# Turning the probabilities of two self attentions on VectorE, with a reordered first cross attention

## The chip, the cores and the metric

One core of one Trainium2 chip runs the kernel. The time is the device time of one execution in microseconds, and the lower the better. The engines are named as the profile names them: PE is TensorE's matmul (PEld its weight load), DVE is VectorE, ACT is ScalarE, POOL is GpSimd and SP is SyncE, which here only issues DMAs.

## What is computed

A two layer transformer over 32 batches of 32 tokens with 128 features, all in float32. Each layer has a cross attention to a context of 257 positions per batch, a self attention inside each batch of 32 tokens, and a mixture of eight experts. The change touches the first cross attention, both self attentions, and the place of a matrix exponential (a Taylor series by Horner's rule) that the first mixture needs much later.

The two self attentions have 16 heads of 8 features. Cut to what matters:

```python
# layer 0 ("c" in the kernel)
q, k, v = split_heads(layernorm(x) @ w_qkv + b_qkv)
attn = softmax(einsum('bhnd,bhmd->bhnm', q, k) * 8**-0.5)
x = x + einsum('bhnm,bhmd->bhnd', attn, v) @ w_proj + b_proj
# layer 1 ("f"): q, k, v each come out of softmax(h @ K.T) @ V,
# the scores are masked causally, and the projection is of the same kind
```

## The kernel before, in words

The 1024 tokens lie as 8 tiles of 128 partitions (four batches of 32 each), in two groups of four tiles. The stages follow one another and are called b (first cross attention), c (first self attention), d (first mixture), e (second cross attention), f (second self attention with its following feed-forward), g (second mixture). Each engine has its own instruction list, written out by hand in order; semaphores are the only link between engines, so an instruction that waits holds up everything behind it on its engine. PSUM is eight banks; group g owns banks 4g to 4g+3, reached as `group_bank(g, k)`.

A self attention (helpers `pe_self_attention`, `dve_self_attention`, `act_self_attention`, and four POOL helpers) works like this. The keys are spread by head with a mask (`keys_by_head`, L500, on DVE for half of group 0 and on POOL for the rest). PE makes the scores (L773) in tiles of 32 rows and 32 columns of its array: partition b*32+q holds, for one quarter a of four heads, tile j, head h and key k, the score of query q. In f a causal mask is first put into the banks with one matmul per bank (L765). DVE takes the largest score of each head (L817) and subtracts it (L818), ACT exponentiates (L842). Then PE multiplies copies of the values' source (`v_in`, made by ACT at L534) with the value weights (L784), DVE masks the result by head into `v_heads` (L823), and PE turns the probabilities with its own transposes (L792), which ACT copies out of PSUM (L847). PE forms the weighted averages with 64 matmuls of 128 rows and 32 columns per group (L801). Meanwhile POOL sums the probabilities in halves (L527, L528), DVE finishes the sums and inverts them (L828, L829), POOL spreads the inverses over the features (L544), PE turns those (L807), ACT copies them (L851), and DVE multiplies (L832) into `oT`, the transposed output; in c, ACT adds the value bias (L1462). PE projects `oT` (L1060 in c, L1304 in f), DVE adds to x (L1688), and the next stage's layer norm begins: statistics (L721, L728, L731) on DVE, the power -1/2 on POOL (L490), normalisation on DVE (L744).

The first cross attention b begins with the context coming in by DMA (SP's queue, L375) together with the integer mask in two halves of four tiles (L378). PE multiplies query and key weights (L913 to L916), turns the context (L954) and the normalised tokens, makes the turned queries (L960) and the product of each token with the key bias (L978), and multiplies the output weights (L932 to L934). POOL makes an additive mask of each tile (`make_mask`, L605) and adds the token's bias product to it (`add_q_bk`, L610); DVE adds mask and scores and takes the extremum in one instruction (`b_masked`, L1613); ACT exponentiates. The loop over tiles has, in PE's order, scores of tile t+1, the turn of tile t's probabilities, the turn of tile t-1's sum, two context turns, the average, and the projection of tile t-1 (L1016), after which DVE updates x (L1665). In between stand the pieces of the matrix exponential: PE's products (L920, L928), three Horner steps (PE L944, DVE L1603), and PE's transposes of the result (L1043).

Of the kernel before, what the change touches and what calls it, by code (L numbers as in the profile page):

```python
# [25 lines left out]
def perceiver(nc, io, out_d):  # L26
# [4 lines left out]
    with ctx:  # L31
        def sb(name, shape, dt=fp32):
# [9 lines left out]
                          (("inv", TILES, GROUPS), ("probsT", TILES, TILES))})  # L42
# [3 lines left out]
            "exp": {"b": TILES, "c": GROUPS, "f3": GROUPS, "f": GROUPS, "fp": GROUPS, "ff": TILES},  # L46
            "pT": {"b": TILES, "c": TILES, "f3": 3 * GROUPS, "f": TILES, "fp": GROUPS, "ff": TILES},
# [3 lines left out]
                          (("v_in", GROUPS), ("v", TILES), ("v_heads", TILES), ("k_heads", 1), ("k_heads_late", GROUPS), ("sums", GROUPS), ("shifted", GROUPS * HG), ("inv_tok", GROUPS),  # L51
                           ("inv_rows", GROUPS), ("oT", GROUPS), ("k_p", GROUPS), ("kT", GROUPS))})
        in_stages.update({
            "q_p": {st: GROUPS for st in "cef"}, "qT": {st: GROUPS for st in "cef"},
            "x_bias": {st: GROUPS for st in "bce"}, "obT": {st: GROUPS for st in "ce"}, "projected": {st: GROUPS for st in "ce"},
# [75 lines left out]
        head_sum = sb("head_sum", [P, GROUPS, HG, TPG * HPG])  # L131
        head_inv = sb("head_inv", [P, GROUPS, HG, TPG * HPG])
# [112 lines left out]
        def v_heads(g):  # L245
            return (r4 if g == 0 else r1)[:, TPG * 512:2 * TPG * 512].rearrange("p (j b n) -> p j b n", j=TPG, b=BPT)
# [4 lines left out]
        def probs_rows(g):  # L251
            return r3[:, g * 2048:(g + 1) * 2048].rearrange("p (m k) -> p m k", k=NQ)

        def quarter_sums(g):

            return aT[:, g * GW:(g + 1) * GW].rearrange("p (m k) -> p m k", k=NQ // 4)

        def v_in(g):

            return r6[:, g * 2048:(g + 1) * 2048].rearrange("p (j b n) -> p j b n", j=TPG, b=BPT)  # L260

        def probsT(g):
            return r6[:, g * 2048:(g + 1) * 2048].rearrange("p (j a n) -> p j a n", j=TPG, a=HG)
# [14 lines left out]
        w_qk = w_aT[:, :, :].rearrange("p i n -> p (i n)")[:, 0:P + 3]  # L278
        w_vo = w_aT[:, :, :].rearrange("p i n -> p (i n)")[:, P + 4:2 * P + 4]
# [85 lines left out]
        def _(sp):  # L365
# [3 lines left out]
            for c, name in ((BQ0, "L0_xattn_bq"), (BK0, "L0_xattn_bk")):  # L369
                sp.dma_start(cols[:, c:c + 1], io[name].rearrange("(p a) -> p a", a=1)).then_inc(sem("b_w_loaded"), 16)  # L370
# [134 lines left out]
        def dve_k_heads(v, ph):  # L505

            v.wait_ge(*nth(ph + "_kT", 1))
            for j in range(2):
                i = keys_by_head(nc.vector, 0, j)
            i.then_inc(sem(ph + "_k_heads"), 1)  # L510

        def pool_k_heads(gp, ph):

            for g in range(GROUPS):
                gp.wait_ge(*nth(ph + "_kT", g + 1))
                for j in range(2 * (1 - g), TPG):
                    i = keys_by_head(nc.gpsimd, g, j)
                i.then_inc(sem(ph + "_k_heads_late"), 1)

        def pool_sums(gp, ph, g):  # L520

            gp.wait_ge(*nth(ph + "_exp", g + 1))
            if g:
                gp.wait_ge(*nth(ph + "_sums", g))
            each = probs_rows(g)
            half = h[:, :, :].rearrange("p t d -> p (t d)").rearrange("p (m k) -> p m k", k=NQ // 2)
            link(gp, "g", nc.gpsimd.tensor_tensor(half, each[:, :, 0:NQ // 2], each[:, :, NQ // 2:NQ], ALU.add))  # L527
            nc.gpsimd.tensor_tensor(quarter_sums(g), half[:, :, 0:NQ // 4], half[:, :, NQ // 4:NQ // 2], ALU.add).then_inc(sem(ph + "_sums"), 1)  # L528

        def act_v_in(a_, ph, g, src, ready):  # L530
            a_.wait_ge(*nth(ready, g + 1))
            for j in range(TPG):
                tile = src[:, g * GW + j * P:g * GW + (j + 1) * P].rearrange("p (b k) -> p b k", b=BPT)
                i = nc.scalar.activation(v_in(g)[:, j, :, :].rearrange("p b (h k) -> p b h k", h=HPG),  # L534
                                         tile.unsqueeze(2).broadcast_to([P, BPT, HPG, NQ]), ACT.Copy)
            i.then_inc(sem(ph + "_v_in"), 1)

        def pool_inv_tok(gp, ph, g):

            gp.wait_ge(*nth(ph + "_sums", GROUPS))  # L540
            gp.wait_ge(*nth(ph + "_inv", g + 1))
            for j in range(TPG):
                dst = h[:, g * TPG + j, :].rearrange("p (a h d) -> p a h d", a=HG, h=HPG)
                i = nc.gpsimd.tensor_copy(dst, head_inv[:, g, :, j * HPG:(j + 1) * HPG].unsqueeze(3).broadcast_to([P, HG, HPG, HD]))  # L544
            i.then_inc(sem(ph + "_inv_tok"), 1)
# [18 lines left out]
        def _(gp):  # L564
# [49 lines left out]
            expm_add(2, 1)  # L614
            make_mask(0)
            expm_add(1, 2)
            expm_add(0, 3)
            add_q_bk(0)
            make_mask(1)
            add_q_bk(1)  # L620
            pool_add_row(gp, "b", 0, bo_row, ("b_w", 2))
            for t in range(2, TILES):
                make_mask(t)
# [1322 lines left out]
```

## Time and profile before

| | |
|---|---|
| median of three runs | 555.93 us (555.52 to 557.77) |
| profiled execution | 558.41 us, span 556.7 us |
| PE busy | 476.5 us (86%), 4798 matmul records |
| DVE busy | 328.3 us (59%) |
| ACT busy | 267.7 us (48%) |
| POOL busy | 195.2 us (35%) |
| chain that ended last | PE 58%, DVE 15%, issue 9%, POOL 9%, ACT 7% |
| mean granted clock of TensorE | 0.93 of full speed |

The span is the time between the first and the last instruction of the profiled execution; its own time of 558.41 us holds some 1.7 us more around it. "Busy" sums an engine's instructions. The chain follows back, from the last instruction, what released each; "issue" in it is time in which an engine waited for nothing that the profile shows. In the timeline a float32 matmul appears as two MATMUL records with two weight loads, a transpose as one of each.

### The profile page before, as it was taken

Reading aid. Unit: us, or ns where it says so; the run is one execution under the profiler, and the core shown is the slowest. Engines: PE = TensorE matmul, PEld = TensorE weight load, DVE = VectorE, ACT = ScalarE, POOL = GpSimd, SP = SyncE. Lnnn points to the kernel's source line nnn. Section 1 sums busy time; section 2 is a strip of 40 time slices with the busy share of each in tenths; the row PEclk is TensorE's granted clock in tenths of the full one; section 3 lists DMA queues with packets and bytes.
Section 4 is the critical chain, followed back from the end, with each engine's and each line's share of the span. In section 5 each row is a group of like instructions: output and inputs, shape, how many; then the busy total and the mean of one; then the engine's idle time right before and its main releaser. Section 6 shows DMA issues by size and latency. Waiting matters only on the chain.

```text
span 556.7 us, 13228 instructions
## 1 busy us (share of the span) xinstructions
PE 476.5 (86%) x4798; PEld 379.2 (68%) x4798; DVE 328.3 (59%) x1153; ACT 267.7 (48%) x708; POOL 195.2 (35%) x305
## 2 busy tenths in 40 slices
PE   4996694999999996699999999855877497999996
PEld 4863583899999996366666766543576376788885
DVE  4376666522122215579888889874394657655555
ACT  2563643444344432277777788726736180322220
POOL 4684752131111130355655565420453301112110
PEclk9999797798999999789999999987899697899999
DMA  9924000000111120011100130000000000012111
GB/s 242 275 61 132 23 2 2 1 26 13 39 38 38 38 94 2 0 40 40 41 30 11 38 96 1 2 1 0 1 3 22 1 0 1 1 29 57 28 38 38
DMA packets 30960, 21.50 MB, mean 39 GB/s; under 512 B 3824, under 2 KB 28864, under 8 KB 30912
## 3 DMA queue, kind: packets, MB, share of 16 engines
q1 hardware_dynamic: 30080, 20.47, 13.2%
q8 instruction: 30, 0.49, 0.4%
q10 hardware_dynamic: 832, 0.39, 0.3%
q14 instruction: 18, 0.15, 0.1%
HBM read 20.33 MB, written 0.52 MB: 37 GB/s over the span
## 4 chain that ended last, share of the span: by engine, by line
PE 58%; DVE 15%; issue 9%; POOL 9%; ACT 7%; DMA 1%; POOLq 0%; SPq 0%; DVEq 0%
PE bank L352 15%; PE bank L1095 10%; PE bank L1370 5%; POOL rstd L490 2%; ACT r L1513 2%; POOL r L662 2%; PE bank L1211 2%; PE bank L784 2%; DVE h L744 2%; ACT r L1547 2%; DVE r L818 1%; PE bank L1182 1%; DVE head_max L817 1%; DVE r L1784 1%; PE bank L954 1%
## 5 line engine op out<-in xcount | busy, mean ns | idle before, releaser
L352 PE MATMUL bank<-parts 128*128 128x512 f32 x384 | 100.3, 416 | 1.5 <-DVE r L1904 1.1
L352 PEld LDWEIGHTS bank<-parts 128*128 128x128 f32 x384 | 74.8, 201 | 20.8 <-DVE r L1904 4.8
L898 DVE SCALAR_TENSOR_TENSOR kT<-bank,w_token,kT 128x128 f32<-128x128 f32 x120 | 33.9, 344 | 62.8 <-PE bank L1095 52.6
L1477 ACT ACTIVATE r<-bank,b_now 128x512 f32<-128x512 f32 x64 | 43.3, 690 | 47.4 <-PE bank L352 47.3
L1513 ACT ACTIVATE r<-r,e_min 128x257 f32<-128x257 f32 x128 | 63.3, 498 | 4.8 <-DVE e_min L1784 4.6
L1095 PE MATMUL bank<-w,r 128*128 128x128 f32 x512 | 58.6, 275 | 0.0
L1095 PEld LDWEIGHTS bank<-w,r 128*128 128x128 f32 x512 | 58.1, 192 | 0.3
L554 POOL CAST parts<-w 128x512 fp32r<-128x512 f32 x16 | 9.8, 612 | 109.9 <-DMA w<-in_L_ffn_w 48.9
L1784 DVE CUSTOM_DVE_ANT_0 r<-bank,r 128x257 f32<-128x257 f32 x128 | 46.9, 421 | 2.1 <-PE bank L1198 1.0
L490 POOL TENSOR_TENSOR rstd<-var_eps,minus_half 128x4 f32<-128x4 f32 (+1 forms) x14 | 17.1, 1223 | 85.6 <-DVE var_eps L731 67.5
L1589 ACT ACTIVATE r<-bank 128x512 f32<-128x512 f32 x32 | 19.2, 599 | 50.8 <-PE bank L352 50.8
L662 POOL TENSOR_SCALAR r<-r 128x257 f32<-128x257 int32 x32 | 35.7, 1116 | 13.2 <-DMA r<-in_mask_Bx1x1xS_ik 13.2
L753 PE MATMUL bank<-ident,h 128*128 128x128 f32 x48 | 12.4, 408 | 28.7 <-DVE h L744 28.4
L1904 DVE TENSOR_TENSOR r<-bank,r 128x512 f32<-128x512 f32 x32 | 22.0, 691 | 23.6 <-ACT r L1589 23.5
L1211 PE MATMUL bank<-ident,r 128*128 128x128 f32 x256 | 34.5, 279 | 0.0
L753 PEld LDWEIGHTS bank<-ident,h 128*128 128x128 f32 x48 | 8.0, 204 | 32.6 <-DVE h L744 27.0
L1370 PEld LDWEIGHTS bank<-w,r 128*128 128x128 f32 x256 | 29.7, 192 | 0.6
L1370 PE MATMUL bank<-w,r 128*128 128x128 f32 x256 | 29.7, 275 | 0.0
L679 POOL TENSOR_TENSOR aT<-e_inv,same_q 128x128 f32<-128x128 f32 x32 | 12.8, 401 | 46.4 <-DVE e_inv L1791 46.4
L1211 PEld LDWEIGHTS bank<-ident,r 128*128 128x128 f32 x256 | 28.6, 143 | 0.4
L1182 PEld LDWEIGHTS bank<-w_e,r 128*128 128x128 f32 x128 | 17.0, 192 | 13.2 <-POOL r L666 11.1
L1793 DVE COPY r<-bank 128x512 f32<-128x512 f32 x32 | 21.7, 678 | 5.7 <-PE bank L1211 5.1
(330 smaller groups left out, 998.8 us busy)
## 6 DMA issues: line engine op xcount, KB each, us to landing
r<-in_mask_Bx1x1xS_ik SPq DMA_DIRECT2D x8, 514.0 KB, 3.8
r<-in_ctx SPq DMA_DIRECT2D x8, 512.0 KB, 7.1
w<-in_L_ffn_w SPq DMA_DIRECT2D x16, 256.0 KB, 2.9
r<-in_mask_BxSxS_ik SPq DMA_DIRECT2D x2, 514.0 KB, 6.5
w<-in_L_ffn_W SPq DMA_DIRECT2D x8, 128.0 KB, 2.3
w<-in_L_ffn_V SPq DMA_DIRECT2D x8, 128.0 KB, 2.3
w<-in_L_ffn_W_out SPq DMA_DIRECT2D x8, 128.0 KB, 2.1
x<-in_x SPq DMA_DIRECT2D x1, 512.0 KB, 5.1
```

Source lines behind the costliest of these rows:

```text
L352: i = nc.tensor.matmul(out, w1_part(slot, w)[:, cols_].bitcast(fp32r), gx(x_part(a), g).bitcast(fp32r), start=n == 0, stop=n == 2)
L490: nc.gpsimd.tensor_tensor(rstd[:, 0:n, sl], var_eps[:, 0:n, sl], mh, ALU.pow).then_inc(sem(ph + "_rstd"), 1)
L662: nc.gpsimd.tensor_scalar(e_keep[:, b, 0:NK], e_mask[slot][:, b, :], 0, 0.0, ALU.is_equal, ALU.is_equal)
L898: i = nc.vector.scalar_tensor_tensor(moe[:, t, :], bank[4 + g][:, j * P:(j + 1) * P], w_token[:, :, :].rearrange("p e t -> p (e t)")[:, ba ...
L1095: i = nc.tensor.matmul(bank[4 + g][:, j * P:(j + 1) * P], hidden(slot)[:, c, t * P:(t + 1) * P], w2[:, slot, c, :], start=c == 0, stop=c == 3)
L1182: i = nc.tensor.matmul(bank[4][:, c * D:(c + 1) * D], e_ctx[:, b, c * P:(c + 1) * P], w_e[:, 2, :], start=True, stop=True)
L1211: i = nc.tensor.transpose(bank[5 + c][:, g * P:(g + 1) * P], e_probs[b][:, g, c * P:(c + 1) * P], ident[:, :])
L1370: i = nc.tensor.matmul(bank[4 + g][:, j * P:(j + 1) * P], hidden(slot)[:, c, t * P:(t + 1) * P], w2[:, slot, c, :], start=c == 0, stop=c == 1)
L1477: nc.scalar.activation(hidden(slot)[:, c, g * GW:(g + 1) * GW], bank[n % 4][:, :], ACT.Gelu, bias=b1_now[:, slot, c:c + 1]).then_inc(sem(" ...
L1513: i = nc.scalar.activation(e_probs[b][:, g, :], e_probs[b][:, g, :], ACT.Exp, bias=e_min[:, n:n + 1], scale=-1.0, accum_out=e_sum[:, n:n + 1])
L1784: i = nc.vector.tensor_tensor_reduce(out=e_probs[b][:, g, :], in0=bank[g][:, 0:NK], in1=e_add[:, b, 0:NK], scale=1.0, scalar=3e38, op0=ALU ...
L1904: nc.vector.tensor_tensor(hidden(slot)[:, c, g * GW:(g + 1) * GW], bank[2 * (n % 2)][:, :], silu_b(n), ALU.mult).then_inc(sem("g_hidden"), 1)
```

## The change

In both self attentions the probabilities are turned in blocks of 32 by 32 by DVE's own transpose, straight from SBUF to SBUF, and PE's transposes with ACT's copies are gone. The averages become matmuls of 32 rows and 32 columns, one for each quarter, tile, head and batch, whose nine moving columns are a head's eight values and a one, so that the sum of the probabilities comes out as the ninth column. The values are made by plain matmuls in the head of the stage (`pe_values`) and copied by ACT (`act_values`). Two of the four subtractions of the maximum move from DVE to POOL (`pool_shift`), after ACT has copied the raw scores out of PSUM. DVE divides the averages by the sums, PE turns them, and ACT copies them with the bias into `oT`.

The core of it:

```diff
+        def pe_values(ph, g, k, src, vw):
+            for j in range(TPG):
+                t = g * TPG + j
+                i = nc.tensor.matmul(group_bank(g, k)[:, j * P:(j + 1) * P], src[:, t * P:(t + 1) * P], vw, start=True, stop=True)
+            i.then_inc(sem(ph + "_v"), 1)
...
+            def averages(g, a):
+                pe.wait_ge(*nth(ph + "_probsT", HG * g + PROBS_AT[a]))
+                for j in range(TPG):
+                    for h_ in range(HPG):
+                        at = (j % 2) * H * (HD + 1) + (a * HPG + h_) * (HD + 1)
+                        for b in range(BPT):
+                            rows = slice(b * NQ, (b + 1) * NQ)
+                            i = nc.tensor.matmul(group_bank(g, j // 2)[rows, at:at + HD + 1],
+                                                 probsT(g)[rows, a, (j * HPG + h_) * NQ:(j * HPG + h_ + 1) * NQ],
+                                                 v_heads(g)[rows, j, a * HPG + h_, :], start=True, stop=True, tile_position=(b * NQ, b * NQ))
+                if a == 3:
+                    i.then_inc(sem(ph + "_out"), 1)
+            for g in range(GROUPS):
+                head_scores(g)
+            for a in (0, 2, 1, 3):
+                averages(0, a)
+            averages(1, 0)
+            pe_transpose_group(pe, 0, h, 2, [(ph + "_o", 1)]).then_inc(sem(ph + "_o_p"), 1)
+            for a in (2, 1, 3):
+                averages(1, a)
+            pe_transpose_group(pe, 1, h, 2, [(ph + "_o", 2)]).then_inc(sem(ph + "_o_p"), 1)
...
+            def turn(g, a):
+                v.wait_ge(*nth(ph + "_exp", HG * g + PROBS_AT[a]))
+                nc.vector.transpose(probsT(g)[:, a, :], probs(g)[:, a, :, :].rearrange("p j n -> p (j n)")).then_inc(sem(ph + "_probsT"), 1)
...
+            most(0, 2)
+            most(0, 3)
+            shifted(0)
+            turn(0, 0)
+            turn(0, 2)
+            most(1, 2)
+            most(1, 3)
+            turn(0, 1)
+            turn(0, 3)
+            shifted(1)
+            for a in (0, 2, 1, 3):
+                turn(1, a)
+            for g in range(GROUPS):
+                divided(g)
```

`most` is the maximum of a quarter, `shifted` the maximum and the subtraction of quarters 0 and 1, `divided` two reciprocals and two multiplications per group. Head of c, and the Horner steps there:

```diff
+                if g == 1:
+                    pe.wait_ge(sem("taylor"), HORNER)
                 nc.tensor.matmul(group_bank(g, 1)[:, :], w_qkv[:, D:2 * D], gx(hT, g), start=True, stop=True).then_inc(sem("c_k_p"), 1)
                 nc.tensor.matmul(group_bank(g, 2)[:, :], w_qkv[:, 0:D], gx(hT, g), start=True, stop=True).then_inc(sem("c_q_p"), 1)
...
+                if g == 0:
+                    pe_horner(2)
+                else:
+                    for i_ in range(3):
+                        i = nc.tensor.transpose(bank[0][:, i_ * P:(i_ + 1) * P], taylor[:, i_, :], ident[:, :])
+                    i.then_inc(sem("taylorT_p"), 1)
+                pe_values("c", g, 3, hT, w_qkv[:, 2 * D:3 * D])
+            pe.wait_ge(sem("taylorT"), 1)
+            pe_self_attention(pe, "c", False)
```

In the loop of the first cross attention on PE, Horner's step 0 now stands in the iteration of tile 7 before its average, and step 1 in the one after it, before tile 7's projection:

```diff
+                if t == TILES - 1:
+                    pe_horner(0)
+                if t == TILES:
+                    pe_horner(1)
```

POOL's order there, and the front of d on DVE, where the second loop over groups and its wait are gone:

```diff
-            for t in range(2, TILES):
+            for t in range(3):
                 make_mask(t)
+            for t in range(TILES):
+                if t + 3 < TILES:
+                    make_mask(t + 3)
                 add_q_bk(t)
...
-            v.wait_ge(*nth("c_x", GROUPS))
-            for g in range(GROUPS):
+                v.wait_ge(*nth("c_x", g + 1))
                 dve_layer_norm(v, "d", g, x, twice=True)
-            for g in range(GROUPS):
                 dve_normalise(v, "d", g, x, n=1)
```

Further, the first stage's start: the bias columns are loaded on ACT's queue and the exponential's generators on SP's; PE multiplies query and key weights first; the exponential's cube and the output weights' products move behind the scores of tile 0; the product of each token with the key bias is made by DVE (eight multiply-and-sum instructions) in place of PE's L978. In c, POOL adds the projection's bias row to x after the key copies and subtractions. In f, each group's values follow its keys on PE.

## Rows read from the trace of the kernel before

**Rows 1.** The chain in order of time, 53 to 86 us: start, length, what
```profile
53.90 2.08 PE bank L1051 x2
...
58.17 1.91 PE bank L773 x98
...
65.63 9.72 PE bank L784 x64
...
81.58 1.35 issue
...
84.66 0.62 ACT oT L1462
```

**Rows 2.** The timeline, lines L801, L773, L832: start, length, engine, idle time before
```profile
78.77 1.30 PE L801 MATMUL bank<-r 128*32 128x32 f32 x128
...
82.94 0.51 PE L801 MATMUL bank<-r 128*32 128x32 f32 x35 [1.35 <-issue]
...
400.28 1.90 PE L773 MATMUL bank<-r,qT 32*32 32x128 f32 x128
...
424.36 0.90 PE L801 MATMUL bank<-r 128*32 128x32 f32 x81 [0.92 <-issue]
...
426.51 0.69 DVE L832 TENSOR_TENSOR oT<-bank,aT 128x512 f32<-128x512 f32 x1 [2.25 <-ACT aT L851]
```

**Rows 3.** The page's DMA queues: packets, MB, share of 16 engines
```profile
q8 instruction: 30, 0.49, 0.4%
```

**Rows 4.** Windows of stage c: length, busy time and count per engine, clock, DMA, GB/s
```profile
59.80:60.00 0.20, 0.20 (x23) 0.00 (x0) 0.00 (x0) 0.20 (x1) 0.20 (x1) 1.00 0.36 82
60.00:63.40 3.40, 1.95 (x132) 1.58 (x128) 3.23 (x5) 3.28 (x7) 3.21 (x4) 1.00 0.00 0
63.40:63.60 0.20, 0.00 (x0) 0.00 (x0) 0.17 (x2) 0.10 (x1) 0.00 (x0) 1.00 0.33 82
63.60:74.80 11.20, 9.17 (x61) 9.21 (x62) 10.89 (x18) 3.78 (x6) 8.34 (x6) 0.70 0.08 23
...
80.40:80.60 0.20, 0.20 (x6) 0.03 (x4) 0.00 (x0) 0.00 (x0) 0.00 (x0) 1.00 0.30 82
80.60:83.80 3.20, 1.85 (x133) 1.68 (x132) 0.69 (x1) 0.60 (x1) 0.00 (x0) 1.00 0.00 0
83.80:84.00 0.20, 0.20 (x3) 0.00 (x0) 0.00 (x0) 0.00 (x0) 0.00 (x0) 1.00 0.30 82
```

**Rows 5.** The timeline, DVE on 512 columns, out of PSUM and in SBUF
```profile
60.10 0.69 DVE L817 TENSOR_REDUCE head_max<-bank 128x16 f32<-128x512 f32 x1 [6.40 <-PE bank L773]
...
94.79 0.43 DVE L858 CAST parts<-hT 128x512 fp32r<-128x512 f32 x1 [0.52 <-ACT hT L1399]
```

**Rows 6.** The mask's DMA and POOL's mask lines: duration ns min/median/max, first and last start
```profile
L378 SPq DMA_DIRECT2D r<-in_mask_BxSxS_ik x2: 434/1396/2359, 7.4 to 16.3; - x2
...
DMA to landing us min/median/max: 5.3/6.5/7.8
...
L605 POOL TENSOR_SCALAR r<-r x8: 1092/1096/1122, 15.6 to 39.3; 128x257 f32<-128x257 int32 x8
...
L610 POOL TENSOR_SCALAR r<-r,q_bk x8: 941/942/956, 22.0 to 40.6; 128x257 f32<-128x257 f32 x8
```

**Rows 7.** The timeline of DVE in the first cross attention
```profile
18.00 0.55 DVE L1603 SCALAR_TENSOR_TENSOR taylor<-bank,r 128x384 f32<-128x384 f32 x1
...
25.41 0.42 DVE L1613 CUSTOM_DVE_ANT_0 r<-bank,r 128x257 f32<-128x257 f32 x1 [0.99 <-POOL r L610]
...
47.96 0.35 DVE L1665 SCALAR_TENSOR_TENSOR x<-bank,row_inv,x 128x128 f32<-128x128 f32 x1 [0.69 <-PE bank L1016]
```

**Rows 8.** The timeline of the front of stage d, DVE and POOL
```profile
86.59 0.69 DVE L1688 TENSOR_TENSOR x<-x,bank 128x512 f32<-128x512 f32 x1 [1.20 <-PE bank L1060]
...
89.85 3.27 POOL L490 TENSOR_TENSOR rstd<-var_eps,minus_half 128x8 f32<-128x8 f32 x2 [10.32 <-DVE var_eps L734]
...
93.15 1.11 DVE L744 TENSOR_SCALAR h<-x,mean_var,rstd 128x128 f32<-128x128 f32 x4 [0.50 <-POOL rstd L490]
```

More of the change, by code:

```diff
@@ L515, in pool_k_heads @@
                 gp.wait_ge(*nth(ph + "_kT", g + 1))
-                for j in range(2 * (1 - g), TPG):
+                nc.gpsimd.memset(v_heads(g)[:, :, :, HD:HD + 1], 1.0)
+                for j in range(2, TPG):
                     i = keys_by_head(nc.gpsimd, g, j)
                 i.then_inc(sem(ph + "_k_heads_late"), 1)
[L520 to L545, printed above, removed]
+        MOST_AT, PROBS_AT = (3, 4, 1, 2), (1, 3, 2, 4)
@@ L613, in _ @@
                 pool_rstd(gp, "b", g, 1)
[L614 to L621, printed above, removed]
[L622 removed]
+            for t in range(3):
                 make_mask(t)
+            for t in range(TILES):
+                if t + 3 < TILES:
+                    make_mask(t + 3)
                 add_q_bk(t)
[L625 to L626 removed]
+                if t == 1 or t == 4:
+                    pool_add_row(gp, "b", t // TPG, bo_row, ("b_w", 2))
+            for k in range(3):
+                expm_add(2 - k, k + 1)
             for g in range(GROUPS):
                 pool_rstd(gp, "c", g, 1)
+            pool_k_heads(gp, "c")
+            for g in range(GROUPS):
+                pool_shift(gp, "c", g)
             for g in range(GROUPS):
@@ L974, in _ @@
             ctx_turn(2)
-            pe.wait_ge(sem("b_w"), 2)
             b_turned_queries(1)
-            for t in range(TILES):
-                i = nc.tensor.matmul(bank[5][:, t:t + 1], hT[:, t * P:(t + 1) * P], w_qk[:, P + 1:P + 2], start=True, stop=True)
-            i.then_inc(sem("b_qbk_p"), 1)
             pe.wait_ge(sem("ctx_last_loaded"), 16)
@@ L1039, in _ @@
                     b_project(t - 1)
-                if t == 1:
-                    pe.wait_ge(sem("taylor"), HORNER)
-                    for i_ in range(3):
-                        i = nc.tensor.transpose(bank[7][:, i_ * P:(i_ + 1) * P], taylor[:, i_, :], ident[:, :])
-                    i.then_inc(sem("taylorT_p"), 1)
             pe.wait_ge(sem("c_w_loaded"), 16 * 6)
@@ L1449, in _ @@
                     b_exp(t + 1)
-                if t == 1:
-                    out_of_bank(taylorT[:, :, :], three(bank[7]), ("taylorT_p", 1), "taylorT")
+                if t == 2:
+                    a_.wait_ge(sem("expm_a"), 2)
+                    for k, over in ((2, 56), (1, 20), (0, 2)):
+                        nc.scalar.activation(square_k[k], square, ACT.Copy, scale=1.0 / (over << 2 * SQUARINGS)).then_inc(sem("expm_a"), 1)
             a_.wait_ge(sem("c_w_loaded"), 16 * 6)
@@ L1458, in _ @@
                 out_of_bank(gx(qT, g), group_bank(g, 2)[:, :], ("c_q_p", g + 1), "c_qT", bias=cols[:, BQ:BQ + 1])
-            act_self_attention(a_, "c", hT, "c_hT")
-            for g in range(GROUPS):
-                a_.wait_ge(*nth("c_oT", g + 1))
-                nc.scalar.activation(gx(oT, g), gx(oT, g), ACT.Identity, bias=cols[:, BV:BV + 1]).then_inc(sem("c_obT"), 1)
+                act_values(a_, "c", g, 3)
+            out_of_bank(taylorT[:, :, :], three(bank[0]), ("taylorT_p", 1), "taylorT")
+            act_self_attention(a_, "c", cols[:, BV:BV + 1])
             nc.scalar.preload_act_table(ACT.Gelu)
```

310 lines of the change are left out of this document (143 added, 167 removed).

## The prediction

> **What bounds the kernel now.** I read the page first: TensorE (PE) is busy in 86% of the span and holds 58% of the chain that ended last. An average over stages does not price a change in three stages, so I next took the chain in order of time for each of them. In the first self attention ("c") it runs from the first score matmul at 58.17 us to the end of the copy of oT at 85.28, mostly over PE: L784, then L792 and L801, and inside L801 a piece of 1.35 us that is called only "issue" [rows 1]. The timeline shows it again: with 35 of the 128 matmul records of L801 still to do PE stands still, with every operand there, and goes on at 82.94; in the second self attention ("f") the same line stalls for 0.92 us [rows 2]. Nothing in the code waits at either place.
>
> The page's DMA part names the suspect. Queue q8 of kind "instruction" moved 30 packets with 0.49 MB, 16 KB each [rows 3]. Cut finely, the windows show one packet at 59.8, one at 63.4, one at 80.4 and one at 83.8, with no other transfer inside either pair; in 60.0 to 63.4 PE executed 132 matmuls and 128 weight loads, in 80.6 to 83.8 it was 133 and 132 [rows 4]. So a packet is about 256 PE instructions, each record of MATMUL or LDWEIGHTS being one. Around the stall the packets lie 3.4 us apart; the other pair, 3.6 us apart, had no such stall, because PE waited for POOL in between. L801 itself needs 1.30 us for 128 records and their loads, 256 instructions [rows 2]: PE can execute a packet in 1.3 us and gets one in about 3.4. I call this period L. In the rest of the kernel PE's instructions are long enough (L784: 64 records in 9.72 us) to hide it [rows 1].
>
> The Trainium skill, page "Runtime: NRT & Kernel Launch", section "Instruction fetch mechanics", says that engines fetch blocks of 16 KiB, 256 instructions, the next while the present one executes, and that crossing a block is mostly hidden, since instructions issue more slowly than blocks fill. The block size is what the trace shows; "mostly hidden" fails in the two stalls.
>
> **The change, part by part.**
>
> *Averages.* Before, one self attention has, after its scores, 64 records of L784, 32 of L792 and 256 of L801, with as many weight loads: 704 instructions. The new `averages` are 4 tiles x 4 heads x 4 batches = 64 matmuls of 32x32 with 9 columns for each of 4 quarters and 2 groups: 512 matmuls. L773, of the same 32x32 shape, writes 128 MATMUL and 128 LDWEIGHTS records for 64 matmuls, so these are 2048 instructions, 8 packets; with the scores' 512 the stretch from the first score matmul is 10 packets. Its length, counted from that matmul: the packet in execution is on average half done (0.95 us at the scores' 1.9 us per packet); nine more follow at L each; the last part takes 1.1; then the last division on DVE (two reciprocals and two multiplications out of PSUM, 1.3), turning on PE 0.65, ACT's copy 0.7 and 0.15 for handing over. That is 4.85 + 9L. With L = 3.4 it is 35.45 us. Before it was 27.1 in "c" (58.17 to 85.28) and 26.9 in "f" (400.28 to the end of oT at 427.20) [rows 1, 2]. Cost: **+8.35 and +8.55 us**.
>
> The bounds of L. Above, 3.6 [rows 4]. Below, what PE needs by itself, 1.3; then DVE sets the pace. Its chain: scores 1.95; four maxima and two subtractions 3.9 (0.69 each [rows 5]; a maximum and the subtraction that depends on it take 1.32 together); two turns, two maxima, two turns, two pairs, four turns. The trace shows no DVE transpose; it is bounded by a copying DVE instruction of this size, 0.43 (L858, SBUF) and 0.69 (out of PSUM) [rows 5], and could take 1.3 if it runs at half their rate. I take 0.65, nearest to the PSUM row. Then DVE is done turning after 15.05, and division, turn on PE, the three averages that stand behind it in PE's order (3.75), division, turn and copy make 23.4. With L = 3.4 PE ends its averages at about 32.7, so dearer turns (8 x 0.65 = 5.2 more) still hide beneath it. POOL's share of the subtractions (1.10 for 257 columns in L605 [rows 6], so at most 2.2 for 512) ends at about the time at which its exponentials are due, and anything late there is beneath the 32.7 as well. The value in the sum follows from the row with the stall.
>
> *What DVE, ACT and POOL lose* (v_in, the masked copies, sums, 1/sum on tokens) lay on the path only through PE's waits; with PE last, it returns nothing.
>
> *Front of the first cross attention.* Query and key weights come first, bias columns on ACT's queue, the matrix exponential's products go behind. The weights' product needs no longer wait for the last bias column, and 4 to 5 us of PE work leave the path, so scores of tile 0 come some 5 us earlier. But POOL now does make_mask(t+3) before add_q_bk(t): add_q_bk(1) stands behind make_mask(4), which needs the second half of the mask. That DMA is issued at 16.3 and takes 7.8 to land: 24.1. Plus 1.10 and 0.94 it is 26.1 [rows 6], and tile 1's masking started at 25.41 before [rows 7]. From there the loop, in which PE is the chain, therefore runs no earlier than now; without Horner's last transposes in it PE gains 0.15. If the mask were no limit, it would be 4 us.
>
> *Horner's steps.* Two move into the loop's end. PE's step 0 stands before average(7) (six records, 0.65); step 1 stands before the projection of tile 7 and waits for DVE's step (0.55, as L1603), which waits for PE's first. Behind it waits the x update of tile 7, at 47.96 now [rows 7], then statistics, POOL's power, and all of "c". Following the chain it comes at 49.6: **+1.65**, less 0.15. The other steps lie beside POOL's power and PE's wait for group 1. Below, if DVE runs ahead, 0.65.
>
> *Head of "c".* The taylor transposes and group 1's values now precede the scores (0.35 + 0.85 on PE, then two ACT copies 1.1). Against that L1051 of group 1 took 2.08 us right after a gap on PE [rows 1], and PE now has work in that gap. I take +0.3, nearly even; with everything there at L1051's slow pace it would be +2.8. The x row additions of POOL move behind the key copies, where nobody waits.
>
> *Front of "d".* Both groups' update, statistics and normalisation become one sequence per group, so DVE stands in POOL's power of group 0 (3.27 for the two, 1.64 each) before it touches group 1. A group takes 0.70 + 0.90 + 0.65 + 1.75 + 1.13 = 5.1, two 10.2, where from the first x update at 86.59 to the end at 94.28 it is 7.7 now [rows 8]; group 0's projection starts 0.85 earlier, beside ACT's copy. **+1.65**.
>
> *Front of "f".* The values' eight records of group 0 stand before group 1's queries: **+0.85**.
>
> Sum: 1.5 + 0.3 + 8.35 + 1.65 + 0.85 + 8.55 = +21.2 us against the profiled execution (558.41 with a span of 556.7). That execution is 2.5 above the median of the runs, 555.93, so 577.1; I say **577**.
>
> **Rivals.**
> 1. *Fetching stays hidden* (the runs of averages are broken by waits for turns, in which packets could come ahead). Then 23.4 holds in both: -3.7 - 3.5, with the other +4.3 it is -2.9: 553. This is the faster side; it decides at 4.85 + 9L = 24.85, L = 2.2. For it: 8 waits among the averages, and only two stalls in the whole trace. Against: a wait lets one further packet in, and there are eight. That is also what the skill's page would have. Chance 0.17.
> 2. *The early front carries through as well*, if the mask's second half lands by 20: 4 less. With rival 1 it is 549 (chance 0.05); with the stall 573, inside my forecast.
> 3. *The clock.* After PE's idle time before L784 the granted clock averaged 0.70 over 63.6 to 74.8 [rows 4], between the levels of 1.2 and 2.4 GHz. With sparse averages the projections of "c" and its head could run at the lower one: +2.8 and about +1 on each side's projections: 582. The averages themselves would need 2.6 a packet, still under L. Chance 0.14.
> 4. *The turns don't come in time:* a DVE transpose above 2.2 us would put DVE last, 580 and more; nothing in the trace speaks for it. Chance 0.04.
>
> **How the numbers follow.** My forecast, 570 to 580, has 0.57; the rest, 0.03, lies between it and no change. With rivals 3 and 4 that is 0.75 for slower by over 0.5% (2.8 us, about what a measurement of this kernel can tell from no change) and, of rivals 1 and 2 (0.22) together, 0.19 for faster. Within 0.5%: 0.06. L from 3.1 to 3.6 with 18 crossings gives 571.7 to 581, the likeliest case's own range with its other terms 568 to 583; to leave out no more than 2 in 10 it has to reach rival 1: 552 to 585.
>
> **What would show it.** Right: "issue" pieces of 1 to 2 us inside the averages' line, instruction packets 3.3 to 3.6 us apart while they run, about 16 more packets on q8, the stretch from the first score to oT 33 to 37 us, DVE idle waiting for PE. Wrong: packets closer than 2.2 us apart, or averages of 1.3 us each right behind DVE's turns. For the front: POOL idle before make_mask(4) until about 24 us, and tile 1's masking at 25 to 26. For "d": POOL's two powers no longer back to back.

## Result and profile after

The changed kernel takes 586.02 us (median of four runs, 584.4 to 588.88) against 555.72 for the kernel before on the same chip: 1.055 times as long, 95% interval 1.049 to 1.061. The prediction was 577, with a range of 552 to 585. The direction and the main mechanism were right; the time lies 9 us above the predicted one and 1 us outside the range.

The profiled execution is one of 584.4 us, 26.0 above the profiled execution before, where the prediction's sum was 21.2. The rest of the 9 us is scatter between executions: the one profiled before lies 2.7 us above its median, the one after 1.6 below. Between the medians the difference is 30.3.

Lines of the page of the changed kernel: span, PE's busy time, the granted clock in 40 slices, the queue of instructions, the averages.

```profile
span 582.7 us, 15921 instructions
...
PE 479.3 (82%) x6158; PEld 383.3 (66%) x6158; DVE 328.6 (56%) x1170; ACT 255.1 (44%) x685; POOL 181.8 (31%) x289
...
PEclk9999855589999999789999999977955779799999
...
q8 instruction: 41, 0.67, 0.5%
...
L770 PE MATMUL bank<-r 32*32 32x9 f32 x2048 | 29.9, 195 | 26.7 <-issue 23.8
```

The averages (L770) are 2048 matmul records for both stages, and in front of them PE is idle for 26.7 us, of which 23.8 is "issue": nothing in the profile holds it up. Queue q8 brought 41 packets instead of 30 [rows 3], 11 more and not the predicted 16: I had not taken off the 704 instructions, 2.75 packets, that each stage lost. The timeline of the changed kernel shows the beat (start, length, engine, line; idle time before in brackets):

```profile
62.34 2.80 PE L756 MATMUL bank<-r,qT 32*32 32x128 f32 x194 [1.07 <-ACT taylorT L1403]
...
66.58 1.04 PE L756 MATMUL bank<-r,qT 32*32 32x128 f32 x62 [1.43 <-issue]
68.89 0.75 PE L770 MATMUL bank<-r 32*32 32x9 f32 x66 [1.27 <-DVE r L801]
70.59 1.89 PE L770 MATMUL bank<-r 32*32 32x9 f32 x128 [0.95 <-issue]
74.05 1.89 PE L770 MATMUL bank<-r 32*32 32x9 f32 x128 [1.57 <-issue]
74.35 2.48 DVE L801 STREAM_TRANSPOSE r<-r 128x512 f32<-128x512 f32 x4
77.79 1.89 PE L770 MATMUL bank<-r 32*32 32x9 f32 x128 [1.84 <-issue]
...
92.19 1.89 PE L770 MATMUL bank<-r 32*32 32x9 f32 x128 [1.84 <-issue]
...
96.76 0.57 DVE L806 RECIPROCAL head_inv<-bank 128x32 f32<-128x32 f32 x2 [13.07 <-PE bank L770]
...
99.33 0.69 ACT L858 ACTIVATE oT<-bank,cols 128x512 f32<-128x512 f32 x1 [11.54 <-PE bank L729]
```

PE executes 128 matmul records and 128 weight loads in 1.89 us, then stands still for 1.6 to 1.8, then the next 256 instructions run. The starts are 3.46 or 3.74 us apart. In these runs the granted clock is 0.50, the 1.2 GHz level (the number behind the five engines):

```profile
70.59:72.48 1.89, 1.89 (x128) 1.79 (x128) 1.86 (x5) 0.64 (x2) 1.70 (x2) 0.50 0.04 9
```

DVE's last turns end at 76.83, and it then waits for PE, 13.07 us in one piece before the last division. The DMA view of 68.5 to 97 us, in 40 slices of 0.71 us, shows what arrives meanwhile:

```profile
GB/s 0 0 0 0 23 0 0 0 0 23 0 0 0 0 69 256 55 12 0 23 0 0 0 0 23 0 0 0 0 23 0 0 0 0 23 0 0 0 0 0
```

The slices with 23 GB/s are the 16 KB packets of q8 (the third lies in the slice of 69 GB/s, where a load of weights begins), five slices or 3.56 us apart. Packet, run, stall: it is the stall of [rows 1, 2], now in every block. In windows of 0.1 us the packets stand at 71.6, 75.1, 82.5, 86.1, 89.5 and 93.2, and PE's next run starts 2.3 to 2.7 us after each; before the change PE went on at 82.94, 2.5 us after the packet of 80.45. What passes in these 2.5 us no view shows.

The stages side by side, as windows (length, busy time and count of PE, PEld, DVE, ACT, POOL, then the granted clock, the DMA share and GB/s): first score to oT in c, front of d, d and e up to the scores of f, first score to oT in f, the feed-forward attention, the rest. Before:

```profile
58.17:85.28 27.11, 20.83 (x616) 19.43 (x616) 18.89 (x30) 14.82 (x27) 16.12 (x20) 0.87 0.05 13
85.28:99.04 13.76, 7.85 (x41) 6.90 (x42) 10.43 (x41) 3.65 (x5) 3.76 (x3) 0.71 0.00 1
99.04:400.28 301.24, 272.45 (x2493) 211.63 (x2493) 174.29 (x697) 172.88 (x508) 104.03 (x194) 0.93 0.08 27
400.28:427.20 26.92, 20.86 (x629) 18.86 (x628) 18.80 (x31) 13.00 (x24) 16.85 (x20) 1.00 0.04 13
427.20:451.51 24.31, 14.59 (x56) 8.78 (x57) 16.64 (x54) 9.68 (x32) 4.51 (x4) 0.79 0.00 1
451.51:556.60 105.09, 94.22 (x574) 81.52 (x572) 58.67 (x189) 27.67 (x51) 13.48 (x14) 0.94 0.09 25
```

After:

```profile
62.34:100.02 37.68, 21.90 (x1293) 19.89 (x1294) 15.06 (x28) 8.36 (x14) 11.29 (x13) 0.59 0.05 11
100.02:116.11 16.09, 8.49 (x39) 7.44 (x38) 10.26 (x40) 2.92 (x4) 3.80 (x3) 0.50 0.01 2
116.11:412.41 296.30, 269.03 (x2508) 210.40 (x2508) 175.09 (x699) 171.80 (x507) 104.76 (x196) 0.95 0.08 28
412.41:450.01 37.60, 22.38 (x1297) 19.89 (x1297) 16.40 (x29) 8.18 (x14) 9.99 (x10) 0.61 0.04 11
450.01:477.15 27.14, 17.91 (x62) 11.81 (x61) 16.75 (x53) 9.67 (x32) 4.50 (x4) 0.72 0.00 0
477.15:582.60 105.45, 94.07 (x574) 81.23 (x572) 59.02 (x189) 27.63 (x51) 13.50 (x14) 0.95 0.09 26
```

| stretch | predicted | measured |
|---|---|---|
| b and head of c (to the first score, 58.17 and 62.34) | +1.8 | +4.2 |
| c, first score to oT | +8.35 | +10.6 |
| front of d | +1.65 | +2.3 |
| d, e, front of f | +0.85 | -4.9 |
| f, first score to oT | +8.55 | +10.7 |
| feed-forward attention | 0 | +2.8 |
| the rest | 0 | +0.4 |
| sum | +21.2 | +26.0 |

### The profile page after: what moved, and what is told of

Same layout as the page of the kernel before. It is cut to its first block, busy times and chain, and to the rows that moved or that the text cites. A ratio compares the mean times of both kernels' runs of the same rounds, so it can differ in the third digit from the quotient of the medians.

```text
span 582.7 us, 15921 instructions
## 1 busy us (share of the span) xinstructions
PE 479.3 (82%) x6158; PEld 383.3 (66%) x6158; DVE 328.6 (56%) x1170; ACT 255.1 (44%) x685; POOL 181.8 (31%) x289
## 4 chain that ended last, share of the span: by engine, by line
PE 56%; DVE 15%; issue 12%; POOL 8%; ACT 6%; SPq 1%; DMA 1%; POOLq 0%; DVEq 0%; ACTq 0%
PE bank L346 14%; PE bank L1102 10%; PE bank L770 5%; PE bank L1376 5%; PE bank L1218 2%; POOL rstd L483 2%; POOL r L640 2%; PE bank L729 2%; ACT r L1515 2%; DVE r L1792 1%; ACT r L1549 1%; PE bank L1189 1%; DVE h L720 1%; DVE stats L697 1%; PE bank L1232 1%
## 5 line engine op out<-in xcount | busy, mean ns | idle before, releaser
L346 PE MATMUL bank<-parts 128*128 128x512 f32 x384 | 98.4, 410 | 1.6 <-DVE r L1912 1.3
L346 PEld LDWEIGHTS bank<-parts 128*128 128x128 f32 x384 | 73.3, 197 | 20.4 <-DVE r L1912 5.2
L770 PE MATMUL bank<-r 32*32 32x9 f32 x2048 | 29.9, 195 | 26.7 <-issue 23.8
L770 PEld LDWEIGHTS bank<-r 32*32 32x32 f32 x2048 | 28.0, 145 | 29.4 <-issue 26.0
L729 PE MATMUL bank<-ident,h 128*128 128x128 f32 x64 | 16.4, 406 | 31.6 <-DVE h L720 28.6
L1912 DVE TENSOR_TENSOR r<-bank,r 128x512 f32<-128x512 f32 x32 | 22.1, 692 | 23.4 <-ACT r L1592 23.4
L729 PEld LDWEIGHTS bank<-ident,h 128*128 128x128 f32 x64 | 10.6, 202 | 35.0 <-DVE h L720 27.9
```

Of the source, the lines that this page charges most:

```text
L346: i = nc.tensor.matmul(out, w1_part(slot, w)[:, cols_].bitcast(fp32r), gx(x_part(a), g).bitcast(fp32r), start=n == 0, stop=n == 2)
L729: i = nc.tensor.transpose(group_bank(g, k)[:, j * P:(j + 1) * P], src[:, g * TPG + j, :], ident[:, :])
L770: i = nc.tensor.matmul(group_bank(g, j // 2)[rows, at:at + HD + 1], probsT(g)[rows, a, (j * HPG + h_) * NQ:(j * HPG + h_ + 1) * NQ], v_hea ...
```

## Experiments

Theory: the two attentions are paced by the fetching of PE's instructions, 256 in about 3.6 us. The rivals were PE's own execution (columns, or the lower clock), DVE's turns, and PE's sequencer issuing no faster. Ratios are to the kernel before, with 95% intervals; the changed kernel has 1.055. First score to oT is 37.7 and 37.6 us in the changed kernel.

**Half the instructions, as many columns.**

```diff
-                    for h_ in range(HPG):
+                    for h_ in (0, 2):
...
-                            i = nc.tensor.matmul(group_bank(g, j // 2)[rows, at:at + HD + 1],
+                            i = nc.tensor.matmul(group_bank(g, j // 2)[rows, at:at + 2 * (HD + 1)],
```

> The changed kernel with 256 instead of 512 matmuls of averages in each self attention, each writing 18 columns (the values and sums of two heads) instead of 9: as many columns in all, half the PE instructions. The probabilities of every second head are left out (its neighbour's take their place). Theory (a packet of 256 PE instructions arrives every 3.6 us): 1024 instructions = 4 packets less in each stage, 4 x 3.6 = 14.4 us each, some 29 us in all, and up to 4 more where the clock comes back: 553 to 558 us; 8 packets less on q8 (33 instead of 41). Rival A (the columns, or PE's pace at the lower clock, set the time): columns unchanged, so no change, 586. Rival B (the averages wait for DVE's turns): DVE's work unchanged, 586. Rival C (each run of 128 records costs its 1.89 us and the stalls have another cause): 4 runs less per stage, 7.6 us each, 571.

560.03 us, ratio 1.008 (1.004 to 1.011): 26 us less than the changed kernel. q8 moved 33 packets, 8 fewer. First score to oT is 23.3 us in c (62.77 to 86.09) and 24.4 in f (401.38 to 425.78), that is 14.4 and 13.2 less, or 3.6 and 3.3 a packet. Rivals A and B (586) fall, C (571) too.

**As many instructions, three times the columns.**

```diff
-                            i = nc.tensor.matmul(group_bank(g, j // 2)[rows, at:at + HD + 1],
+                            i = nc.tensor.matmul(group_bank(g, j // 2)[rows, at:at + WIDE * (HD + 1)],
```

> The changed kernel with as many matmuls of averages, but 27 columns each instead of 9 (two neighbouring heads' columns, which the next matmul writes over, are computed in vain). Theory (fetching): as long as 128 records need less than about 3.6 us, the added work fills the stalls, and the averages keep a period of 3.5 to 3.7 us: within 3 us of the changed kernel, 583 to 589; if a busier PE keeps the clock up, the feed-forward attention and the gating get 2 to 4 us back: 582. Rival A (PE's own work sets the time): 128 records go from 1.89 to over 3 us with the stalls still behind them, some 9 us a stage: 600 and more.

586.28 us, ratio 1.059 (1.049 to 1.069): no different from the changed kernel. (At the edges of the quarters a neighbour's columns stay written over some heads'; the work is the same.) A run of its timeline:

```profile
77.72 1.93 PE L776 MATMUL bank<-r 32*32 32x27 f32 x128 [2.09 <-issue]
81.18 1.92 PE L776 MATMUL bank<-r 32*32 32x27 f32 x128 [1.54 <-issue]
```

1.92 us instead of 1.89, in the same beat and at the same granted clock (0.50 in 81.18 to 83.10). The Trainium skill, page "TensorEngine Tiling (Array Packing)", section "Instruction Overhead", says that a matmul with one column takes as long as one with 60; for 9 and 27 columns these rows agree. The clock did not come back for the added columns (mean 0.882 against 0.885), so that part of the expectation failed.

**The same instructions executed, a quarter of them fetched.**

```diff
-                for j in range(TPG):
-                    for h_ in range(HPG):
...
+                with pe.Fori(0, HPG):
+                    for j in range(TPG):
...
+                            i = nc.tensor.matmul(group_bank(g, j // 2)[rows, at:at + HPG * (HD + 1)],
```

> The changed kernel with each call of averages written as a loop of four turns over the same 16 matmuls (64 PE instructions in the code, 256 executed), each writing 36 columns. Left out: the probabilities of three heads of every four (those of the first take their place). As many PE instructions are executed as in the changed kernel, four times as many columns are written, a quarter of the instructions has to be fetched. Theory (the stalls are fetching): the code of a stage is 512 instead of 2048 instructions, some 12 packets less on q8 in all (29); no pieces of 1.6 us of issue inside a loop; 256 instructions in 1.9 to 2.4 us instead of 3.6, so 9 to 13 us less in each stage: 560 to 568 us. Rival (PE's sequencer cannot issue these small instructions faster than 256 in 3.6 us, the packets only go along with it): as many are executed, so 586 or more.

566.96 us, ratio 1.023 (1.019 to 1.027), 29 packets. First score to oT is 27.4 us in c and 27.2 in f, 10.3 and 10.4 less. In c the averages run on:

```profile
70.64 10.60 PE L770 MATMUL bank<-r 32*32 32x36 f32 x640 [1.22 <-DVE r L802]
...
84.64 3.47 PE L770 MATMUL bank<-r 32*32 32x36 f32 x224 [0.20 <-issue]
```

640 records without a stall, 2.1 us for 128 (granted clock 0.77 on the mean; the 224 records at 84.64 ran at 1.00). So PE's sequencer can issue them; what it cannot do is get new ones in time. This is the run that separates fetching from issuing. The lower clock is not the cause of the stalls either: the one of 1.43 us ahead of 66.58 in the changed kernel and the one ahead of 82.94 before the change both fell at a clock of 1.00. The Trainium skill, page "Runtime: NRT & Kernel Launch", section "Instruction fetch mechanics", warns that a taken branch breaks the prefetch where its target is not in the current window of two pages, and that kernels prefer full unrolling where possible. The branches of this loop over 64 instructions, a quarter of a packet, showed no such stall, and the loop was the faster form.

**The front of b.**

```diff
-            for t in range(3):
+            for t in range(TPG):
                 make_mask(t)
             for t in range(TILES):
-                if t + 3 < TILES:
-                    make_mask(t + 3)
+                if t >= TPG:
+                    make_mask(t)
                 add_q_bk(t)
```

> The changed kernel with POOL making the masks of tiles 0 to 3 first and those of tiles 4 to 7 each just before its own bias, so that the bias of tiles 1 to 3 no longer stands behind the second half of the mask. My account of the front (add_q_bk(1) behind make_mask(4), which starts at 24.42 when the mask lands): tile 1's masking comes at about 21.6 instead of 26.68, tile 2's at about 23.5 to 25 instead of 30.03, and the last x update of the first cross attention 4 to 5 us earlier than 52.30: 581 to 582. Rival (the contexts' landing or PE sets the pace, POOL is only the last one named): the last x update moves by less than 1 us, 585 to 586.

579.9 us, ratio 1.047 (1.037 to 1.056), 6 less, where 4 to 5 were expected. DVE's masking of tiles 1 and 2 and its last x update, in the changed kernel and then in this one:

```profile
26.68 0.43 DVE L1615 CUSTOM_DVE_ANT_0 r<-bank,r 128x257 f32<-128x257 f32 x1 [6.59 <-POOL r L592]
...
30.03 0.42 DVE L1615 CUSTOM_DVE_ANT_0 r<-bank,r 128x257 f32<-128x257 f32 x1 [1.35 <-POOL r L592]
...
52.30 0.35 DVE L1672 SCALAR_TENSOR_TENSOR x<-bank,row_inv,x 128x128 f32<-128x128 f32 x1 [1.15 <-PE bank L1019]
```

```profile
21.29 0.43 DVE L1615 CUSTOM_DVE_ANT_0 r<-bank,r 128x257 f32<-128x257 f32 x1 [1.31 <-PE bank L992]
...
24.01 0.42 DVE L1615 CUSTOM_DVE_ANT_0 r<-bank,r 128x257 f32<-128x257 f32 x1
...
45.52 0.35 DVE L1672 SCALAR_TENSOR_TENSOR x<-bank,row_inv,x 128x128 f32<-128x128 f32 x1 [1.15 <-PE bank L1019]
```

The last x update comes 6.8 us earlier than in the changed kernel, and 2.4 earlier than before the change (47.96, [rows 7]). So the rest of the rearranged front did save time in b; POOL's order took it away and 4.3 us more.

**The front of d.**

```diff
-                v.wait_ge(*nth("c_x", g + 1))
+            v.wait_ge(*nth("c_x", GROUPS))
+            for g in range(GROUPS):
                 dve_layer_norm(v, "d", g, x, twice=True)
+            for g in range(GROUPS):
                 dve_normalise(v, "d", g, x, n=1)
```

> The changed kernel with the front of d as before: both groups' update and statistics first, then both normalisations, so that DVE does group 1's statistics while POOL takes group 0's power. Theory: from the first x update to the end of the normalisation 10.2 becomes 7.7 to 8.0; of that 1.65 reaches the gating, up to 2.5 if group 0's turning ahead of time bought nothing: 583.5 to 584.5. Rival (what is late there is the projection at the low clock, not the order): no change in the time at which gating starts, 586.

584.18 us, ratio 1.053 (1.043 to 1.063); the time alone cannot tell it from the changed kernel. The trace can: from oT to the first product of d it is 13.67 us instead of 16.09, about as before (13.76), with POOL's two powers in one piece again.

```profile
105.97 3.27 POOL L483 TENSOR_TENSOR rstd<-var_eps,minus_half 128x8 f32<-128x8 f32 x2 [24.86 <-DVE var_eps L710]
```

**Horner's steps.**

```diff
-                if t == TILES - 1:
-                    pe_horner(0)
-                if t == TILES:
-                    pe_horner(1)
...
                     b_project(t - 1)
+                if t == TILES - 1:
+                    pe_horner(0)
+                if t == TILES:
+                    pe_horner(1)
```

> The changed kernel with PE's Horner steps 0 and 1 behind the projections of tiles 6 and 7 instead of ahead of the last averages and the last projection. My account of the tail: step 1's wait for DVE's step 0 stands ahead of the last projection; taken away, the last x update of the first cross attention comes 1.2 to 1.6 us earlier (it was late by 4.3 against before, 2.4 of it from the front): 584 to 585. Rival (the tail is late by the front alone): less than 0.3 us, 586.

588.8 us, ratio 1.061 (1.057 to 1.066): no gain, where 584 to 585 was expected. From the third last x update to the last it is 3.2 us (49.53 to 52.76) instead of 4.4 (47.86 to 52.30), so the tail is 1.2 shorter as expected, but from there to the first score half of it is given back, and this execution's front was 1.7 late. The stretch of d, e and the front of f, whose instructions are those of the changed kernel, took 302.0 us in this execution and 296.3 in the changed kernel's:

```profile
117.63:419.62 301.99, 274.41 (x2509) 213.78 (x2509) 175.32 (x699) 172.63 (x507) 104.50 (x196) 0.93 0.09 27
```

A scatter of that size hides 1.2 us, so the time is inconclusive.

**Fewer instructions for the whole computation.** One matmul per head for all four batches, on block diagonal values:

```diff
-                            i = nc.tensor.matmul(group_bank(g, j // 2)[rows, at:at + HD + 1],
-                                                 probsT(g)[rows, a, (j * HPG + h_) * NQ:(j * HPG + h_ + 1) * NQ],
-                                                 v_heads(g)[rows, j, a * HPG + h_, :], start=True, stop=True, tile_position=(b * NQ, b * NQ))
+                        i = nc.tensor.matmul(out[:, :, h_, :], probsT(g)[:, a, (j * HPG + h_) * NQ:(j * HPG + h_ + 1) * NQ],
+                                             v_blocks(g, j, a * HPG + h_), start=True, stop=True, tile_position=(0, a * NQ))
...
+                nc.vector.transpose(gx(aT, g), h[:, g * TPG:(g + 1) * TPG, :].rearrange("p t n -> p (t n)")).then_inc(sem(ph + "_o_p"), 1)
```

> The whole computation, with the averages in another form: ACT copies each batch's values into its place in a block diagonal (zeros and ones made by POOL beforehand), and one matmul of 128 x 32 with 36 columns does the four batches of a head: 128 matmuls instead of 512 in a stage. Its output lies by heads, and one more 32x32 turn on DVE brings it to oT's order in place of PE's transposes. Theory: 512 PE instructions = 2 packets per stage instead of 8. The leaving out of 4 packets gave 14.3 and 13.2 us; the two more give less than their 7.2, since DVE's chain (about 23 us from the first score matmul) then ends last, and ACT has some 12 more copies of 0.4 to 0.6 us to do per stage: 13 to 16 us less in each, 555 to 561; 29 packets on q8. Rival (ACT's copies come late and the averages wait for them, or the matmuls of 128 rows take longer): under 8 us less a stage, 570 and more.

560.31 us, ratio 1.011 (1.008 to 1.014), 29 packets. The time met the expectation, but by two errors that cancel. First score to oT is 19.7 us in c and 19.6 in f, 18 less than in the changed kernel and 7.4 less than before. And 13 us were lost ahead of it: POOL's clearing of the blocks stood before its first power for c, which came 7.4 us later than in the changed kernel (53.39, 46.01). The other 5.3 were lost between that power and the first score, where PE's clock was 0.50 for the first 10 us and 0.78 after, and 1.00 in the changed kernel.

```profile
46.62 4.25 POOL L525 MEMSET r<- 128x1728 f32 x3 [5.50 <-PE bank L1042]
50.93 2.39 POOL L529 MEMSET r<- 32x48 f32 x12
```

> The whole computation with four edits on the changed kernel: averages by block diagonal values (e6), masks in order of their bias (e3), the two loops before d (e4), Horner's steps behind the projections (e7). If the parts add up, 586 less some 27 (e6), 6 (e3), 2 to 3.5 (e4) and 1.2 (e7): 547 to 552, that is 0.5 to 1.5% faster than the kernel before. Rival (the parts hide one another, or the block copies on ACT cost what the packets give): 555 and more, no faster than before.

548.18 us, ratio 0.990 (0.987 to 0.993), as expected. The clearing was then moved, first behind the third averages of b, then between POOL's two powers:

```diff
-            for g in range(GROUPS):
-                pool_rstd(gp, "c", g, 1)
+            pool_rstd(gp, "c", 0, 1)
+            pool_clear_values(gp, range(1, 3))
+            pool_rstd(gp, "c", 1, 1)
```

> The whole computation as in e8, with POOL's clearing of the block diagonals moved: in e8 (and e6) its 6.6 us stood behind the sixth averages of the first cross attention and ahead of POOL's power for group 0 of c, and the first score matmul came at 64.8 where e3, with the same masks and no clearing there, had it at 55.5. Now one part is cleared behind the bias of tile 3 and the other two, put where the contexts of tiles 0 to 2 lay, behind the third averages. Theory (the power of group 0 was late by the clearing): the first score matmul at 55.5 to 57.5, so 7 to 9 us less than e8's 548: 539 to 542, some 2.5% faster than the kernel before. Rival (what is late there is Horner's products or the loop itself): 545 to 548.

545.25 us, ratio 0.981 (0.976 to 0.987): 2.9 us less than the variant before by the medians and 5 by the ratios, where 7 to 9 were expected; the time lies in the rival's range. The first power was still late, at 43.31, and the first score came at 61.61.

> The whole computation as in e9, without e7's edit (Horner's steps where the change put them), and with the two later parts of the block diagonals cleared by POOL between its two powers for c. In e9 POOL's first power for c stood at 43.31 behind the clearing and the exponential's additions, and DVE had waited 4.99 us for it by 44.38; in e3 it was at 39.23 and the first score matmul at 55.56. Between the powers POOL idled 6.7 us in e3, and the clearing takes 4.2. Theory: the first power at 39 to 40 again, the first score matmul at 55.5 to 56.5 instead of 61.6, 5 us less than e9: 538 to 542. Rival (the second power is then late by the clearing, or PE has caught up by then): under 2 us, 543 to 546.

539.96 us, ratio 0.972 (0.968 to 0.976): faster than both kernels, 46 us less than the changed one, and in the expected range, in part by luck. Its first power stood at 40.88 and its first score at 58.00, not 55.5, so 3.6 of the 5.3 us gained on the variant before lie in b; another 1.7 lie in d, e and the front of f (298.97 instead of 300.68), which the edit does not touch. Its averages in c, and the sixteen records of f's attention output that are taken up below:

```profile
64.55 10.50 PE L799 MATMUL bank<-r 128*32 128x36 f32 x256 [1.49 <-DVE r L825]
...
413.63 2.04 PE L1357 MATMUL bank<-r,aT 128*128 128x128 f32 x16
```

## Why the prediction was right and where it failed

The mechanism held, and four terms of the sum were too small. L, taken as 3.4 us, measured 3.65, which is 4.4 us in the two stages. The loop of b, put at nothing, was 2.4 us late. The feed-forward attention, put at nothing, became 2.8 longer at a lower clock. The front of d grew by 0.7 more than its term. Together they are 10.3 us, and the difference of the medians lies 9.1 above the sum.

*Averages: right in kind, too small in size.* Solved for the measured 37.7, the formula 4.85 + 9L gives L = 3.65, not 3.4. The beat gives nearly the same: eight periods from the run at 66.58, behind the first stall, to the one at 95.65 are 3.63 each, and in f seven periods from 420.37 to 446.20 are 3.69 each. I had taken L from the pair of packets around the stall, 3.4, and kept the other pair, 3.6, as an upper bound [rows 4]. That difference is not in the trace: it comes from windows of 0.2 us. In windows of 0.05 us the pairs are 3.45 and 3.50 apart (length, busy times, clock, DMA share, GB/s):

```profile
59.95:60.00 0.05, 0.05 (x8) 0.00 (x0) 0.00 (x0) 0.05 (x1) 0.05 (x1) 1.00 1.44 328
63.40:63.45 0.05, 0.00 (x0) 0.00 (x0) 0.03 (x1) 0.05 (x1) 0.00 (x0) 1.00 1.32 328
...
80.45:80.50 0.05, 0.05 (x2) 0.00 (x0) 0.00 (x0) 0.00 (x0) 0.00 (x0) 1.00 1.21 328
...
83.95:84.00 0.05, 0.05 (x1) 0.00 (x0) 0.00 (x0) 0.00 (x0) 0.00 (x0) 1.00 1.21 328
```

So 0.1 of the missing 0.25 us is the reading of the pair around the stall. Why the period is another 0.15 longer in the changed kernel was not tried; the clock differs too, 0.50 there and 1.00 here. The half, the loop and the wide columns show that fetching sets the pace, and exclude the columns, DVE's turns and the sequencer. Rival 1 (fetching hidden, 553) falls: the stage takes 37.7 us and not 23.4, with a stall in every block. Rival 4 falls: a turn takes 0.67 to 0.70 us, and in a row of four one ends every 0.62; 0.65 was assumed.

*Front of b: the step that failed is "the loop ... runs no earlier than now", entered as nothing.* The mask came as forecast (`make_mask(4)` starts at 24.42), and tile 1's masking at 26.68, with 26.1 predicted. But before it was 25.41: the prediction's own figure was 0.7 later than that, and the sum has no term for it. Tile 2's masking is late by as much as tile 1's, 30.03 against 28.84. PE, idle for 4.55 us before tile 2's scores, then ran at 0.50 of the clock (eight records of L962 in 1.91 us, 1.04 before):

```profile
29.19:31.10 1.91, 1.91 (x13) 1.58 (x16) 0.51 (x3) 1.19 (x4) 1.83 (x2) 0.50 0.24 41
```

From the second x update on (35.56 against 33.20) the loop was 2.4 us late, and 2.7 at the sixth (47.86 against 45.13). The tail added 1.6, to 4.3, as predicted (1.65); postponing Horner's steps took 1.2 off it. Rival 2's condition, the mask landed by 20, did not come, but its gain was there to be had: with POOL's order changed the last x update came at 45.52.

*Front of d.* From the first x update (101.10) to the end of the normalisation it is 10.2, as predicted, but the stage grew by 2.3, not 1.65: the 0.85 that I took back for the earlier projection of group 0 did not come, since group 1's normalisation ends last either way (111.32). Undone, the 2.4 came back.

*The clock: rival 3, priced too low and in the wrong place.* I gave the projections about 1 us a side and the feed-forward attention nothing. From the first score to oT the granted clock is 0.59 in c and 0.61 in f, a mean of the levels of 1.2 and 2.4 GHz, where it was 0.87 and 1.00, and it is not back at once behind oT. In f sixteen records of the attention output that took 2.05 us before take 3.30 here, and the projection 3.20:

```profile
449.17 3.20 PE L1310 MATMUL bank<-w_aT,oT 128*128 128x128 f32 x16
...
455.77 3.30 PE L1321 MATMUL bank<-r,aT 128*128 128x128 f32 x16
```

The stage became 2.8 us longer. It takes 26.3 to 27.1 us in the profiles of all seven kernels with the averages of 32 rows, and 24.3 to 25.1 in the other five. In the last variant f's attention ran at the full clock, as its window shows, and the sixteen records take 2.04 us. But in the first of the block variants it ran at the full clock too, and there the same records took 3.62 at 0.50; so a full clock in the attention does not alone keep it up behind. The last variant, then two windows of the other:

```profile
389.79:409.10 19.31, 14.69 (x525) 12.76 (x524) 18.08 (x32) 13.13 (x26) 10.01 (x10) 1.00 0.06 17
```

```profile
412.14:431.75 19.61, 14.70 (x525) 12.75 (x524) 18.34 (x33) 13.42 (x26) 10.00 (x10) 1.00 0.06 17
436.39:440.01 3.62, 3.62 (x17) 3.33 (x16) 1.56 (x7) 0.60 (x1) 0.00 (x0) 0.50 0.00 0
```

*d, e and the front of f: scatter between executions, as far as the record shows.* They are 4.9 us shorter in the profiled execution, at a clock of 0.95 instead of 0.93, with nearly the same instructions (2508 matmul records instead of 2493). The change is not shown to have done this: the run with Horner's steps moved executes the changed kernel's instructions there and took 302.0 us at 0.93. Why the clock there differs from one execution to the next is open. So the 26.0 between the two profiles is too small by about this scatter, and the term of 0.85 for the front of f cannot be tested.

The range failed because its upper end took L's bound and the clock as alternatives and had b's loop at nothing; all three came, and they add.

## What to carry to other kernels

Count PE's instructions, not only its matmuls: in straight code 256 of them (a float32 matmul here is four) cost about 3.6 us in this kernel even where they execute in 1.3 to 1.9, and a stretch that executes them faster is paced by fetching. Then make fewer and larger matmuls (block diagonal operands), or a short loop whose code stays. When a sum rests on a period, cut the windows finer than the difference that you read from them, and add the rivals that do not exclude each other. Before a difference between two profiles is called an effect, compare the same stretch in a third one whose instructions there are the same.

## What the runs showed of the hardware

- Float32 matmuls of 32x32 cost nearly the same with 9 and with 27 columns at a granted clock of 0.50: 1.89 and 1.92 us for 128 records. At 1.00, 103 records with 9 columns took 1.03 us (at 418.96 in the changed kernel), that is 1.28 for 128.
- Packets of 256 PE instructions came 3.45 to 3.50 us apart before the change, and the blocks of the changed kernel start 3.63 us apart in c and 3.69 in f.
- One DVE instruction turns 128x512 float32 in 32x32 blocks in 0.67 to 0.70 us, out of SBUF and into it.
- Tripling the columns of the averages did not raise the granted clock (mean of the profiled execution 0.882, against 0.885).
- POOL's zeros cost 4.25 us for 4608 columns of 128 partitions, and 12 fills of 32 partitions another 2.39.
